# Edge rows scaled, centred and turned by TensorE with diagonals, the leaky step shared between TensorE and VectorE, centring in fp32

## The diff under test

Dense centring: the means are no longer split, turned and copied; each tile is centred by one fp32 matmul of the column of means, broadcast, with the negative identity `nident`. Edge rows: VectorE makes eight diagonals `dg` from the scales, and TensorE scales and turns each tile with one fp32 matmul of the rows by its diagonal and subtracts the scaled mean by a second one; ScalarE's ReLU follows on the turned tiles, in place for `pe_s`. Leaky step: for quarters 0 and 1, ScalarE writes 0.8 times the negative part as a positive number (`below`), and TensorE multiplies the quarter again and adds `below` in the same accumulation; VectorE's leaky step is left for quarters 2 and 3. The order of the work on VectorE, ScalarE and TensorE within a step changes with it, and the squares of tiles 10 to 15 move from the second step behind to the first. The semaphore declarations and the start are left out below.

```diff
+PEQ = (0, 1)
...
-        hs = sb("hs", [P, 2, TE, D])
-        hd = sb("hd", [P, 2, TE, D])
+        dg = sb("dg", [P, 2 * TE, P])
+        below = sb("below", [P, 2, 4 * D])
+        nm = sb("nm", [P, 2, 2 * TE])
...
+            dve.tensor_scalar(nident[:], ident[:], -1.0, None, ALU.mult).then_inc(s_const, 1)
...
-            def mean_rest(s, d, k):
-
-                b = s.buf(d, 2)
-                dve.wait_ge(bn_done, s(d + 1))
-                if k:
-                    dve.wait_ge(rest_done, s(d + 1))
-                word, to = ((mean[:, b, 0:TD], upper[:, b, 0, :]), (upper[:, b, 0, :], upper[:, b, 2, :]))[k]
-                high = bst[:, b, 0:TD * 3].bitcast(BF16)[:, (3 if k == 0 else 1)::6]
-                dve.tensor_tensor(to, word, high, ALU.subtract).then_inc((rest_done, parts_done)[k], 1)
...
-                    dve.wait_ge(et_done, s())
+                    dve.wait_ge(hs_ready, s())
...
+                if has(i, -2):
+
+                    dve.wait_ge(ss_done, s(-1))
+                    dve.tensor_tensor(d2[:, 0:TD + TE], ss[:, s.buf(-2), :], guard[:, s.buf(-2), :], ALU.max
+                                      ).then_inc(d2_ready, 1)
+                if has(i, 0):
+                    dve.wait_ge(rs_chain, s() * 2 + 1)
+                    dve.wait_ge(rd_ready, s(1))
+                    dve.tensor_tensor(scs[:, h, :], rs[:, h, :], rd[:, TD + TE:TD + 3 * TE], ALU.mult).then_inc(rs_chain, 1)
+                    if has(i, -1):
+                        dve.wait_ge(et_done, s())
+                    dve.tensor_scalar(nm[:, h, :], mean[:, h, TD:TS], -1.0, None, ALU.mult)
                 if has(i, -1):
                     hh = s.buf(-1, 2)
                     dve.wait_ge(scan_done, s())
                     dve.wait_ge(hdt_done, s())
                     dve.tensor_tensor(prod[:, hh, :], agg[:, hh, :], hdt[:, hh, :], ALU.mult).then_inc(prod_done, 1)
                 if has(i, 0):
-                    dve.wait_ge(rs_chain, s() * 2 + 1)
-                    dve.wait_ge(rd_ready, s(1))
-                    dve.tensor_tensor(scs[:, h, :], rs[:, h, :], rd[:, TD + TE:TD + 3 * TE], ALU.mult).then_inc(rs_chain, 1)
                     dve.wait_ge(rs_chain, s() * 2 + 2)
-                    dve.scalar_tensor_tensor(bia[:, h, :], mean[:, h, TD:TS], -1.0, scs[:, h, :], ALU.mult, ALU.mult
-                                             ).then_inc(affine_ready, 1)
+                    dve.tensor_tensor(dg[:], ident[:].unsqueeze(1).to_broadcast([P, 2 * TE, P]),
+                                      scs[:, h, :].unsqueeze(2).to_broadcast([P, 2 * TE, P]), ALU.mult
+                                      ).then_inc(diag_done, 1)
                 if has(i, -1):
                     dve.wait_ge(u_evac, s() * NQ)
-                    leaky_quarter(s, 0)
-                if has(i, 2):
-                    count_one(s, 2, 0, 0)
-                if has(i, -1):
-                    leaky_quarter(s, 1)
-                if has(i, 2):
-                    count_one(s, 2, 0, 1)
-                if has(i, -2):
-
-                    dve.wait_ge(ss_done, s(-1))
-                    dve.tensor_tensor(d2[:, 0:TD + TE], ss[:, s.buf(-2), :], guard[:, s.buf(-2), :], ALU.max
-                                      ).then_inc(d2_ready, 1)
+                    leaky_quarter(s, 2)
                 if has(i, 1):
                     if has(i, -1):
-                        dve.wait_ge(mt_done, s())
+                        dve.wait_ge(t_done, s() * NQ)
                     stats_dense(s, 1, 0, 4, i)
                 if has(i, -1):
-                    leaky_quarter(s, 2)
-                if has(i, 1):
-                    stats_dense(s, 1, 4, 8, i)
-                if has(i, -1):
                     leaky_quarter(s, 3)
-                if has(i, 1):
-                    stats_dense(s, 1, 8, TD, i)
+                if has(i, 2):
+                    for k in range(2):
+                        count_one(s, 2, 0, k)
                 dve.wait_ge(dd_ready, s(2))
                 dve.reciprocal(rd[:], dd[:]).then_inc(rd_ready, 1)
                 if has(i, 1):
-                    stats_guard(s, 1)
-                    mean_rest(s, 1, 0)
+                    stats_dense(s, 1, 4, 6, i)
                 if has(i, -2):
                     dve.wait_ge(rd_ready, s(2))
                     if has(i, -6):
...
                         dve.wait_ge(late_stored[s.buf(-2)], s.dma(-6))
                     if has(i, -4):
                         dve.wait_ge(out_stored[s.buf(-4)], s.dma(-4))
-                for k in range(4):
+                for k in range(5):
                     if has(i, -2):
                         if k < 2:
                             out_edges(s, k * 2, k * 2 + 2)
                         else:
                             out_dense(s, k * 2 - 4, k * 2 - 2)
                     if has(i, 1):
-                        stats_edges(s, 1, k)
-                        if k == 0:
-                            mean_rest(s, 1, 1)
-                for k in range(2):
+                        stats_dense(s, 1, 6 + k * 2, 8 + k * 2, i)
+                if has(i, 1):
+                    stats_guard(s, 1)
+                for k in range(5):
                     if has(i, -2):
-                        out_dense(s, 4 + 3 * k, 7 + 3 * k)
-                    if has(i, 2):
-                        count_one(s, 2, 1, k)
-                if has(i, -2):
-                    out_dense(s, 10, 13)
+                        out_dense(s, 6 + 2 * k, 8 + 2 * k)
+                    if k < 2:
+                        if has(i, 2):
+                            count_one(s, 2, 1, k)
+                    elif has(i, 1):
+                        stats_edges(s, 1, k - 2)
+                if has(i, 1):
+                    stats_edges(s, 1, 3)
                 if has(i, 2):
                     degrees(s, 2)
-                if has(i, -2):
-                    out_dense(s, 13, TD)
...
-            def copy_means(s, d):
-
-                act.wait_ge(mt_done, s(d + 1))
-                act.copy(mt[:], pe_m[0:3 * TD, 0:P]).then_inc(mt_evac, 1)
-
...
                 def relu_quarter(q):
                     act.wait_ge(t_done, s() * NQ + (q + 1))
                     if q >= 2 or has(i, -1):
-                        act.wait_ge(m_done, s() * NQ + (q - 1))
+                        p, d = (q - 2) % NQ, (-1, 0)[q // 2]
+                        if p in PEQ:
+                            act.wait_ge(y_done, s(d) * len(PEQ) + (PEQ.index(p) + 1))
+                        else:
+                            act.wait_ge(m_done, s(d) * NQ + (p + 1))
                     act.activation(ct[:, q % 2, :], pt[:, q % 2, :], ACT.Relu).then_inc(t_evac, 1)
 
+                def below_quarter(q):
+
+                    if q not in PEQ:
+                        return
+                    act.wait_ge(m_done, s() * NQ + (q + 1))
+                    act.activation(below[:, q % 2, :], pu[:, q % 2, :], ACT.Relu, scale=SLOPE - 1.0).then_inc(below_done, 1)
+
                 def copy_quarter(q):
-                    act.wait_ge(m_done, s() * NQ + (q + 1))
+                    if q in PEQ:
+                        act.wait_ge(y_done, s() * len(PEQ) + (PEQ.index(q) + 1))
+                    else:
+                        act.wait_ge(m_done, s() * NQ + (q + 1))
                     act.copy(ybuf[:, s.buf(), q * 512:(q + 1) * 512], pu[:, q % 2, :]).then_inc(u_evac, 1)
 
-                def relu_rows(to, rows, scale, bias):
-                    for t in range(TE):
-                        last = act.activation(to[:, t, :], rows[:, t, :], ACT.Relu, bias=bias[:, t:t + 1],
-                                              scale=scale[:, t:t + 1])
-                    return last
-
-                def squares(d, first, last):
-
-                    b = s.buf(d)
+                def squares(first, last):
+
+                    b = s.buf(-1)
                     for t in range(first, last):
                         act.activation(junk[:, t, :], ybuf[:, b, t * D:(t + 1) * D], ACT.Square,
                                        accum_out=ss[:, b, t:t + 1])
 
-                if has(i, 0):
-                    act.wait_ge(edge_bn_done, s(1))
-                    if has(i, -1):
-                        act.wait_ge(affine_ready, s())
-                    act.activation(sd[:], m2[:, s.buf(0, 2), TD:TS], ACT.Sqrt, scale=1.0 / D, bias=eps[:, 0:1]
-                                   ).then_inc(sd_ready, 1)
-                if has(i, -1):
-                    act.wait_ge(et_done, s())
-                    if has(i, -3):
-                        act.wait_ge(em_done, s(-2))
-                        act.wait_ge(prod_done, s(-2))
-                    act.copy(hdt[:, s.buf(-1, 2), :], pe_d[:]).then_inc(hdt_done, 1)
-                if has(i, 0):
-                    relu_quarter(0)
-                if has(i, -2):
-                    squares(-2, 10, 13)
-                if has(i, 0):
-                    relu_quarter(1)
```

(169 more changed lines are left out.)

10 lines of the change are left out of this document (removed).

## What the kernel has to compute

```python
def reference(x, src, dst, L0_gnn_W1, L0_gnn_W2):      # x 100000x128, 25,000 edges, dst sorted
    deg = jnp.maximum(segment_sum(ones, dst, 100000), 1.0)
    norm = (deg ** -0.5)[:, None]
    h = jnp.maximum(_layernorm(x, axis=-1), 0.0)
    h_src, h_dst = h[src], h[dst]
    msg = (h_src @ W1 + h_src * h_dst @ W2) * (norm[src] * norm[dst])
    h_N = segment_sum(msg, dst, 100000) + h @ W1
    y = jnp.where(h_N >= 0, h_N, 0.2 * h_N)
    y = y / jnp.maximum(jnp.sqrt(jnp.sum(y * y, axis=1, keepdims=True)), 1e-12)
    return x + y
```

## Baseline

| what | before |
|---|---|
| time, median of 3 (lowest, highest) | 1445.48 us (1440.57, 1458.21) |
| profiled execution, its time | 1412.94 us |
| its span | 1411.3 us |
| TensorE matmul busy | 980.2 us, 69%, 5565 instructions |
| VectorE busy | 850.7 us, 60% |
| ScalarE busy | 785.0 us, 56% |
| GpSimd busy | 642.0 us, 45% |
| mean granted TensorE clock | 0.738 of full speed |

### One profiled run, no edit

How to read it: one execution, slowest core, us unless ns; L and a number is a source line. 1 busy time by engine, 2 the same in 40 slices (tenths; PEclk the granted TensorE clock), 3 DMA queues, 4 the chain that set the end, 5 groups by cost and what they waited for, 6 DMA issues and landing times.

```text
span 1411.3 us, 20692 instructions
## 1 busy us (share of the span) xinstructions
PE 980.2 (69%) x5565; PEld 717.8 (51%) x5565; DVE 850.7 (60%) x2882; ACT 785.0 (56%) x3094; POOL 642.0 (45%) x694
## 2 busy tenths in 40 slices
PE   2225967777776876767668776786686886699980
PEld 1114745555654654555446554564464564467760
DVE  6204856665655665565546655676575665568892
ACT  1004936656645755664546545665565654567781
POOL 3771074544554364364433643445446445432244
PEclk9966976776767776787656666687786667658895
DMA  5310235334434334343343333534433533443342
GB/s 159 121 51 16 79 111 175 103 103 136 155 109 167 113 115 130 111 154 104 107 153 122 118 105 103 182 103 128 164 106 116 181 106 110 151 134 128 124 155 87
DMA packets 68804, 172.85 MB, mean 122 GB/s; under 512 B 14385, under 2 KB 34516, under 8 KB 62436
## 3 DMA queue, kind: packets, MB, share of 16 engines
q1 hardware_dynamic: 49870, 135.41, 28.0%
q0 software_dynamic: 18816, 36.08, 9.2%
HBM read 96.89 MB, written 77.04 MB: 123 GB/s over the span
## 4 chain that ended last, share of the span: by engine, by line
PE 39%; another core or an unknown queue 25%; ACT 20%; issue 11%; DVE 3%; DMA 1%; POOL 0%; SPq 0%; ACTq 0%; DVEq 0%; POOLq 0%
PE pt L1159 11%; PE pu L1173 11%; PE pt L1164 8%; ACT junk L1016 6%; ACT hd L1008 3%; ACT ybuf L1004 2%; PE pe_m L1197 2%; PE pe_m L1199 2%; ACT ct L1000 2%; PE pe_x L1131 2%; PE pe_m L1198 2%; ACT hs L1008 2%; ACT junk L1049 2%; ACT ge L980 1%
## 5 line engine op out<-in xcount | busy, mean ns | idle before, releaser
L1173 PE MATMUL pu<-w,ct 128*128 128x128 f32 x1568 | 287.8, 338 | 95.6 <-issue 71.3
L1164 PE MATMUL pt<-mt,pickb 48*128 48x128 bf16 x784 | 202.2, 258 | 170.7 <-ACT mt L989 141.0
L1159 PE MATMUL pt<-ident,xin 128*128 128x128 f32 x784 | 310.4, 396 | 8.7 <-issue 8.5
L1173 PEld LDWEIGHTS pu<-w,ct 128*128 128x128 f32 x1568 | 245.7, 238 | 114.2 <-issue 80.7
L764 DVE TENSOR_SCALAR_CACHE_REDUCE cjk<-pe_x,s 128x196 bf16<-128x196 f32 x196 | 81.3, 417 | 327.4 <-remote 221.0
L493 POOL COPY sstage<-idx 128x4 int32<-128x4 int32 (+1 forms) x49 | 14.0, 287 | 556.6 <-issue 435.0
L482 POOL DMA_INDIRECT out<-oe,sstage x196 | 211.6, 1080 | 69.2 <-issue 68.9
L1164 PEld LDWEIGHTS pt<-mt,pickb 48*128 48x128 bf16 x784 | 75.6, 96 | 320.5 <-ACT mt L989 153.3
L1004 ACT COPY ybuf<-pu 128x512 f32<-128x512 f32 x196 | 113.5, 579 | 218.9 <-remote 197.1
L1016 ACT ACTIVATE junk<-ybuf 128x128 bf16<-128x128 f32 x784 | 232.8, 305 | 0.0
L477 POOL DMA_INDIRECT xs<-in_x,stage x196 | 205.6, 1049 | 53.3 <-issue 53.3
(11 more groups left out here) (146 smaller groups left out, 1390.8 us busy)
## 6 DMA issues: line engine op xcount, KB each, us to landing
xin<-in_x SPq DMA_DIRECT2D x96, 512.0 KB
out<-xo SPq DMA_DIRECT2D x48, 1024.0 KB, 8.0
srow<-src_rows SPq DMA_DIRECT2D x49, 256.0 KB
edge_rows<-oe SPq DMA_DIRECT2D x49, 256.0 KB, 8.2
same<-same_segment SPq DMA_DIRECT2D x49, 128.0 KB
xs<-in_x,stage POOLq DMA_INDIRECT x196
xd<-in_x,stage POOLq DMA_INDIRECT x196
out<-oe,sstage POOLq DMA_INDIRECT x196
```

The costliest lines, as they stand in the source:

```text
L1159: pe.matmul(pt[:, q % 2, f], xin[:, s.buf(), col * D:(col + 1) * D], ident[:], is_transpose=True, start=True, stop=False)
L1164: last = pe.matmul(pt[:, q % 2, f], pickb[:, col:col + 1].to_broadcast([3 * TD, P]), mt[:], start=False, stop=True)
L1173: last = pe.matmul(pu[:, q % 2, f], ct[:, q % 2, f], w1[:], start=True, stop=True)
```

## Timing with the edit

Slower: a run takes 16.4% more time than it did.

The changed kernel takes 1687.99 us (median of 10 runs, 1676.55 to 1705.34) against 1447.41 us for the kernel before beside it (10 runs). The ratio is 1.164, 95% interval 1.159 to 1.169: 241 us more, 4.9 us per step. An execution more than 1.5% above the fastest of its kernel on the same chip counts as slow and is left out of every ratio and interval, so these can differ by about a point from the quotient of two medians. So the two spans lie 290 us apart and not 241.

The account below looks back on a forecast made before the run. TensorE and the waits it falls into were taken as the limit. Per step, 11.5 us added, less 4.5 us of wait and 5 us for clock, left +2 us, 100 us in all: 1545 us, range 1345 to 1710 us.

Parts of the forecast that it names:

- Work given to TensorE must be paid: TensorE, whole kernel: added work costs time unless it fills idle time; work taken off VectorE and ScalarE is worth little.
- 11.5 us per step of added work: TensorE, per step: centring, edge, second and 512-column products, less the turning of the means, add 11.5 us on 20 us.
- 5 us for a higher clock: TensorE's granted clock, about 0.7 where busy for seven tenths: denser work holds it higher, giving back 5 us per step.
- The leaky step was put at 6.2 us per step: TensorE, two quarters: multiplying again adds 3.1 us per step, and fp32 products of 512 columns, 1.5 us each, add 3.1.
- The edge rows were put at 3.7 us more: TensorE, edge rows: eight transposes of 0.31 us become sixteen fp32 products, adding 3.7 us per step.
- the centring at 1.9 us more: TensorE, dense centring: sixteen products turn from bf16 (0.267 us) into fp32, adding 1.9 us per step.
- The opposite case: TensorE, freed of the means wait, stays at full clock: about 1340 us; faster by over 2% had chance 0.29.
- The step that failed: TensorE's wait for ScalarE's copy of the means, 58.5 us in 13 steps, goes and gives back 4.5 us per step.
- the 98 us that the sum gave: Whole kernel: the terms leave +2 us per step, put at 100 us; slower by over 2% had chance 0.61.

## Looking back

### Why the prediction had the direction and missed the size

**The main cause.** The change gives TensorE work that runs on the path that sets the end, and the part of it with the largest price is the leaky step. With the leaky step of all quarters back on VectorE the ratio to the kernel before was 1.072, against 1.164 for the change: 9.2 of 16.4 points, about 133 of 241 us. On a single chip the same shows with the edge rows put back as well: 1643.27 us with TensorE's leaky step, 1542.69 us with VectorE's. When TensorE did the same extra products with nobody waiting for them and without ScalarE's `below`, and all else stayed as with the leaky step put back, the ratio was 1.183 and not 1.072. So it is the products themselves that cost, and not the hand-over around them. They were 168 us of TensorE's busy time. Leaving only the second products out, with the hand-over kept, gave 1.129, which points the same way within a wide interval (1.107 to 1.151).

**The second cause** is that TensorE needs `ct` and `below` while ScalarE still has squares to do. Leaving ScalarE's squares of the dense rows out took 10.6 points off the changed kernel (1.166 to 1.060) and one point off the kernel before (0.989). The two causes do not add up as separate terms: 9.2 and 10.6 points are more than the 16.4 of the change, as TensorE's products and ScalarE's squares follow one another on one path (in the changed kernel 60% of the chain is TensorE's and 18% ScalarE's), so the two must share part of what they give back. With leaky step and edge rows both put back, which leaves the fp32 centring and the new order, the kernel still took 1.060 of the time before (1.049 to 1.071), though TensorE was busy 967.5 us against 980.2 us; it waited 330.1 us for `ct` against 23.5 us. What these six points are is not settled. ScalarE's squares lie ahead of that `ct`, but so does, 31 times in 49 steps, a wait of ScalarE for VectorE, which in that kernel does two leaky quarters first. Centring, order and this hand-over were not run apart; the groups in the middle of the changed kernel speak against the centring, 5.5 us per step against 4.3 us for the bf16 one, with the transposes beside it 2.3 us cheaper.

**"Work given to TensorE must be paid" was right.** The forecast had 11.5 us per step of added work less 5 us for a higher clock, 6.5 us, 318 us in all; the page shows 258.8 us, 5.3 us per step. Its parts were less good. The leaky step was put at 6.2 us per step and took 4.9: the second products 2.5 and not 3.1, the products of 512 columns 2.3 and not 3.1 (which is a little over the two times 1.5 us that the forecast named). The edge rows were put at 3.7 us more and took 6.6 more, the centring at 1.9 us more and took 1.2 more. By these rows the three parts add up to 12.7 us per step, far more than the 5.3 us of the page, because the records of neighbouring groups overlap and the clock rose. So it is in part luck that the 6.5 us came near.

**The higher clock came, and gave back less than the 5 us per step forecast.** TensorE was busy for 69% of the span at a mean clock of 0.738 before, and for 73% at 0.827 after; with ScalarE's squares left out it was 77% at 0.865. The Trainium skill ("TensorE: Matmul & The Clock Gate", Part 1: The HAM clock gate) says that the default is the throttled state and that activity releases it. By that rule, a TensorE that waits less should run its products faster, and these three traces agree. But its busy share does not settle the clock: the kernel before without squares had 72% at 0.748, the changed kernel with the leaky step put back 71% at 0.803. As to the size, over the whole run the dense products, unchanged in kind and number, took 287.8 us before and 277.9 us after, and the transposes of the dense rows 310.4 and 216.0 us. That is 2.1 us per step for the two, an estimate from these rows, and not all of it need be the clock. The opposite case, TensorE at full clock throughout and 1340 us, did not come about: the mean was 0.827.

**The step that failed** is the wait that was to be given back. The forecast took 4.5 us per step, 220 us, off the time because the wait for ScalarE's copy of the means would go. It went, and next to nothing came back: TensorE's time without work was 431 us before and 462 us after by the spans, 467 and 449 us by the medians. The wait for `ct` took its place (+130 us), and gaps without a releaser grew by 57 us. The 4.5 us were moreover read from one stretch; over the whole run the wait was 141.0 us, 2.9 us per step. Without that term the forecast would have been 1445 + 318 us = 1763 us, too high, but the 241 us that were measured lie closer to 318 than to the 98 us that the sum gave.

**Why that wait was no idle time to be had** can be read in the timeline of the kernel before (start, length, engine, line, what):

```profile
605.75 2.03 PE L1173 MATMUL pu<-w,ct 128*128 128x128 f32 x16
...
610.01 0.58 ACT L1004 COPY ybuf<-pu 128x512 f32<-128x512 f32 x1 [2.71 <-remote]
...
615.08 0.58 ACT L1004 COPY ybuf<-pu 128x512 f32<-128x512 f32 x1 [3.90 <-remote]
615.56 0.26 ACT L989 CAST mt<-pe_m 48x128 bf16<-48x128 f32 x1
...
615.88 0.29 PE L1164 MATMUL pt<-mt,pickb 48*128 48x128 bf16 x1 [6.80 <-ACT mt L989]
```

TensorE's products of the last two quarters have records that end at 607.78 us, but ScalarE, whose copies of these quarters wait for nothing but those products, started them at 610.01 and 615.08 us only, after 2.71 and 3.90 us without work. The copy of the means came right behind, and TensorE's wait of 6.80 us is put down to it. So the time up to 615.08 us goes back to TensorE's own results, which reached ScalarE late, and ScalarE's copy of the means could not have come sooner. A run agrees: with ScalarE's squares of the dense rows left out of the kernel before, TensorE still waited 140.0 us for that copy. The Trainium skill ("Perfetto Trace Analysis", Summary: the profiler window per engine type) says that the end of a TensorE record is an estimate; this stretch agrees, with more than 7 us between record and release. The chain fits this: 25% of it was "another core or an unknown queue" before and 4% after, with TensorE going from 39% to 60%. It follows, as an inference, that TensorE was nearer to being the limit than its 69% showed, and so the leaky products, 168 us of busy time, passed into the time for the most part. Whether TensorE was at work or held up in those microseconds, the trace does not tell.

**What did not come out as TensorE's work alone would have it** is the edge rows. They have 6.6 us per step more of TensorE's time, but putting them back took off only 2.3 points on the same chip (1.166 to 1.143). With the leaky step put back it was 1.2 points more (1.072 to 1.060, on two chips), inside the intervals. TensorE's busy time fell by 91 us, as the clock fell from 0.830 to 0.766. And another path came to the front: VectorE's share of the chain was 28% and TensorE's 15%, against 2% and 59% with the diagonals. ScalarE's squares of the edge rows then waited for VectorE's leaky step of the edge messages 43 times in 49 steps, and TensorE's `ct` stood behind them. The 130 us that ScalarE got more to do are not shown to be in front of `ct`: behind them ScalarE was idle for over 280 us, waiting for the turned rows. How much the diagonals cost if nothing else comes last in their place, no run here tells.

**Moving a wait is not removing it.** With the second `ct` taken right behind the first, and the squares behind both, the wait for `ct` all but vanished (0.7 us), a wait of 149.8 us for `below` came, and the ratio was 1.184.

### What to carry to other kernels

Before counting a wait of the busiest engine as idle time, look at what its releaser had itself waited for: if that is the same engine's late result, there is nothing to fill. When work moves onto that engine, price it at full, then test it alone by doing the products into a buffer whose content is overwritten unread. And what another engine must prepare for a product should not stand behind that engine's row sums; leaving the sums out once, in both kernels, shows what they cost there. When an edit that takes work back brings less than its busy time, look whether the chain has moved to another engine.

### What was unexpected of the hardware

In most steps of the changed kernel TensorE has a stretch of some microseconds in which one to three products start each 0.7 or 1.4 us, without a shown releaser; in the changed kernel's chain from 800 us on:

```profile
800.55 0.96 issue
801.52 0.50 PE pu L1138 x3
802.02 0.93 issue
802.95 0.27 PE pu L1138
```

The kernel before has the like from 634 to 643 us, and there one thing more can be read. The edge products into `pe_m` have records that end at 633.24 us, the lookups into `pe_x` at 633.76 us. The engines that read them start at the end of the stretch:

```profile
642.18 0.58 ACT L1073 COPY msg<-pe_m 128x512 f32<-128x512 f32 x1 [9.01 <-remote]
642.43 0.42 DVE L764 TENSOR_SCALAR_CACHE_REDUCE cjk<-pe_x,s 128x196 bf16<-128x196 f32 x1 [5.18 <-remote]
```

So results whose TensorE records have ended are taken up by the others some 9 us later, when the stretch is over. In the changed kernel the granted clock was 1.00 from 799 to 803 us, inside the stretch, 0.55 from 803 to 806 us and 0.50 from 806 to 810 us: the pairs of records into `pe_s` take 0.43 us each up to 810 us. From 810.3 us on it was 1.00, and those into `pe_d` take 0.22 us. Gaps without a releaser add up to 233 us in the changed kernel and to 176 us in the kernel before. What makes them stays open.
